# Splitting the transposes of the middle activation over two row tiles, in a TensorE program without its loop, in a fused pair of grouped-convolution blocks

## The edit

TensorE's program is written out for all steps where it had a loop over images; the other engines keep theirs. In `out_part`, each transpose of a 128-channel by 112-pixel tile of `mid_sb` becomes two, one of channels 0 to 63 (rows 0 to 63 of the array) and one of channels 64 to 127 (rows 64 to 127), each against a 64 x 64 block of the identity, issued in turn for two different banks. The order of the banks is crossed, so that the two row tiles never write one bank at a time; before the third and the fourth round TensorE waits, on a new semaphore, for the end of its own first and second round. The transposes of the input (`transposes`) and those of `mid_part` stay whole.

```diff
--- before.py
+++ after.py
@@ -52,6 +52,10 @@
 
 
 C1_BANK = (4, 6)
+
+
+CROSSED = ((0, 1), (2, 3), (1, 0), (3, 2))
+HALF = P // 2
 
 
 
@@ -145,6 +149,7 @@
         q_moved = [[sem(f"q{n}_moved_{slot}") for slot in range(2)] for n in range(LAYERS)]
         mid_filled = sem("mid_filled")
         mid_ready = sem("mid_ready")
+        o_half = sem("o_half")
         o_filled = sem("o_filled")
         o_ready = sem("o_ready")
         stored = [[sem(f"stored_{s}_{part}") for part in range(2)] for s in range(2)]
@@ -318,7 +323,7 @@
                         tr.then_inc(mid_filled, 1)
 
             def out_part(s, u, i, part, free):
-                uz, slot = (u - LAG_OUT) % UNITS, (u - LAG_OUT) % 2
+                z, uz, slot = s - LAG_OUT, (u - LAG_OUT) % UNITS, (u - LAG_OUT) % 2
                 if part == 0:
                     pe.wait_ge(q_moved[1][slot], Q_DMAS * (halved(s, u, i, LAG_OUT) + 1))
                 if free is not None:
@@ -335,13 +340,18 @@
                         rows = slice(QUAD * r, QUAD * (r + 1))
                         pe.matmul(ps[0:TILE, r, P * t:P * (t + 1)], q_sb[1][rows, slot, cut], w2_sb[rows, 1, :],
                                   start=False, stop=False, skip_group_check=True)
-                for r in range(CHUNKS):
+                for k, cs in enumerate(CROSSED):
+                    if k >= 2:
+
+                        pe.wait_ge(o_half, 4 * z + 2 * part + k - 1)
                     for t in range(n):
                         cut = slice(TILE * (first + t), TILE * (first + t + 1))
-                        tr = pe.matmul(ps[0:TILE, r, P * t:P * (t + 1)], mid_sb[:, uz, r, cut], ident_sb[:, :],
-                                       start=False, stop=True, is_transpose=True, skip_group_check=True)
-                    if r % 2 == 1:
-                        tr.then_inc(o_filled, 1)
+                        for h, c in enumerate(cs):
+                            rows = slice(HALF * h, HALF * (h + 1))
+                            tr = pe.matmul(ps[0:TILE, c, P * t + HALF * h:P * t + HALF * (h + 1)],
+                                           mid_sb[rows, uz, c, cut], ident_sb[rows, rows],
+                                           start=False, stop=True, is_transpose=True, skip_group_check=True)
+                    tr.then_inc(o_half if k < 2 else o_filled, 1)
 
             def step(s, u, i):
 
@@ -383,7 +393,9 @@
                     conv1(0, 1, xt_sb, (xt_ready, 4 * s + 4), None)
 
             pe.wait_ge(params_loaded, 16 * 2)
-            run_steps(pe, step, 0, IMAGES, TOTAL - 1 + LAG_OUT)
+
+            for s in range(TOTAL + LAG_OUT):
+                step(s, s % UNITS, s // UNITS)
 
         @block.scalar
         def _(act):
```

## What the kernel has to compute

```python
def _L0_conv_ref(x, w1, b1, bn1_*, dw_w, dw_b, bn2_*, bn3_*, w2, b2, bn4_*):   # _L1_conv_ref is the same
    EPS = 0.001
    G = 8
    def bn(x, gamma, beta, mean, var):
        return gamma * (x - mean) * jax.lax.rsqrt(var + EPS) + beta
    def group_conv1x1(x, w, b):
        xg = x.reshape(n, h, wd, g, c // g)
        return jnp.einsum('nhwgc,gcd->nhwgd', xg, w).reshape(n, h, wd, -1) + b
    def channel_shuffle(x, g):
        return x.reshape(n, h, w, g, c // g).transpose(0, 1, 2, 4, 3).reshape(n, h, w, c)
    h = group_conv1x1(x, w1, b1)                       # 512 -> 128 channels, 8 groups
    h = jax.nn.relu(bn(h, bn1_g, bn1_b, bn1_m, bn1_v))
    h = channel_shuffle(h, G)
    h = bn(depthwise3x3(h, dw_w, dw_b), bn2_g, bn2_b, bn2_m, bn2_v)
    h = bn(h, bn3_g, bn3_b, bn3_m, bn3_v)
    h = bn(group_conv1x1(h, w2, b2), bn4_g, bn4_b, bn4_m, bn4_v)   # 128 -> 512
    return jax.nn.relu(x + h)

def reference(x, ...):        # x: (32, 56, 56, 512) float32
    x = _L0_conv_ref(x, ...)
    x = _L1_conv_ref(x, ...)
    return x
```

## Baseline

| | |
|---|---|
| measured time, median of 3 | 2179.09 us (2177.63 to 2180.6) |
| the profiled execution: time, span | 2179.11 us, 2177.3 us |
| TensorE matmuls busy | 2113.1 us, 97% of the span |
| VectorE busy | 1976.9 us, 91% |
| ScalarE busy | 1716.3 us, 79% |
| DMA | 236 GB/s mean; queue q1 85.6% of 16 engines' span |
| share of TensorE in the chain that ended last | 94%; line 341 alone 19% |
| mean of one evacuation of `out_sb` by ScalarE, line 437 | 914 ns, 512 of them |
| granted TensorE clock, mean | 0.99 |

### One profiled run, no edit

How to read it: one execution, slowest core, us unless ns; L and a number is a source line. 1 busy time by engine, 2 the same in 40 slices (tenths; PEclk the granted TensorE clock), 3 DMA queues, 4 the chain that set the end, 5 groups by cost and what they waited for, 6 DMA issues and landing times.

```text
span 2177.3 us, 67542 instructions
## 1 busy us (share of the span) xinstructions
PE 2113.1 (97%) x26146; PEld 1584.5 (73%) x26146; DVE 1976.9 (91%) x2135; ACT 1716.3 (79%) x2307; POOL 6.9 (0%) x9
## 2 busy tenths in 40 slices
PE   4899999999999999999999999999999999999996
PEld 2677777777777777777777777777777777777765
DVE  5899999999999999999999999999999999999993
ACT  2788888888888888888888888888888888888864
POOL 1000000000000000000000000000000000000000
PEclk7999999999999999999999999999999999999999
DMA  4589889899898898889889888889889899899854
GB/s 112 156 249 252 242 246 250 242 245 250 242 246 249 243 246 250 243 244 250 243 245 249 243 245 249 242 246 249 243 246 248 243 247 248 243 247 249 244 174 156
DMA packets 259739, 514.60 MB, mean 236 GB/s; under 512 B 25984, under 2 KB 26240, under 8 KB 259712
## 3 DMA queue, kind: packets, MB, share of 16 engines
q1 hardware_dynamic: 259712, 514.22, 85.6%
HBM read 205.84 MB, written 205.52 MB: 189 GB/s over the span
## 4 chain that ended last, share of the span: by engine, by line
PE 94%; DVE 2%; ACT 1%; DMA 1%; SPq 1%; issue 0%; ACTq 0%; DVEq 0%
PE ps L341 19%; PE ps L314 17%; PE ps L292 17%; PE ps L282 15%; PE ps L306 10%; PE ps L336 9%; PE ps L329 5%; PE ps L310 2%; DVE acc_sb L599 1%; DMA q_sb<-acc_sb 1%; ACT out_sb L437 1%; SPq L212 1%; DMA x_sb<-x 0%; ACT mid_sb L426 0%; PE ps L269 0%
## 5 line engine op out<-in xcount | busy, mean ns | idle before, releaser
L599 DVE SCALAR_TENSOR_TENSOR acc_sb<-h_sb,taps_sb,acc_sb 128x784 f32<-128x784 f32 x2048 | 1952.6, 1028 | 154.3 <-ACT h_sb L406 147.1
L437 ACT ACTIVATE out_sb<-ps 112x1024 f32<-112x1024 f32 (+1 forms) x512 | 441.5, 914 | 233.5 <-PE ps L341 233.5
L426 ACT ACTIVATE mid_sb<-ps 128x896 f32<-128x896 f32 (+1 forms) x512 | 394.2, 822 | 137.0 <-PE ps L314 137.0
L341 PE MATMUL ps<-ident_sb,mid_sb 128*112 128x128 f32 x3584 | 447.9, 277 | 0.0
L314 PEld LDWEIGHTS ps<-ident_sb,x_sb 112*128 112x128 f32 x3584 | 347.3, 142 | 104.2 <-issue 104.2
L341 PEld LDWEIGHTS ps<-ident_sb,mid_sb 128*112 128x112 f32 x3584 | 385.3, 134 | 33.7 <-issue 0.2
L314 PE MATMUL ps<-ident_sb,x_sb 112*128 112x112 f32 x3584 | 401.1, 264 | 0.0
L396 ACT COPY xt_sb<-ps 128x896 f32<-128x896 f32 (+1 forms) x512 | 392.8, 829 | 9.6 <-PE ps L282 9.2
L282 PE MATMUL ps<-ident_sb,x_sb 112*128 112x112 f32 x3584 | 388.1, 260 | 10.6 <-DMA x_sb<-x 8.4
L282 PEld LDWEIGHTS ps<-ident_sb,x_sb 112*128 112x128 f32 x3584 | 358.7, 142 | 14.4 <-issue 12.7
L406 ACT ACTIVATE h_sb<-ps,shift_c 128x448 f32<-128x448 f32 (+1 forms) x512 | 273.8, 586 | 53.4 <-PE ps L292 34.3
(11 more groups left out here) (61 smaller groups left out, 160.5 us busy)
## 6 DMA issues: line engine op xcount, KB each, us to landing
x_sb<-x SPq DMA_DIRECT2D x128, 896.0 KB, 6.0
out<-out_sb SPq DMA_DIRECT2D x128, 896.0 KB, 4.9
q_sb<-acc_sb SPq DMA_DIRECT2D x1024, 98.0 KB, 4.5
x_sb<-x SPq DMA_DIRECT2D x128, 672.0 KB, 5.7
out<-out_sb SPq DMA_DIRECT2D x128, 672.0 KB, 4.0
out_sb<-w SPq DMA_DIRECT2D x1, 128.0 KB, 5.7
ident_sb<-ident SPq DMA_DIRECT2D x1, 64.0 KB, 2.5
out_sb<-w SPq DMA_DIRECT2D x4, 16.0 KB, 4.3
```

The costliest lines, as they stand in the source:

```text
L341: tr = pe.matmul(ps[0:TILE, r, P * t:P * (t + 1)], mid_sb[:, uz, r, cut], ident_sb[:, :], start=False, stop=True, is_transpose=True, skip_ ...
L426: nc.scalar.activation(mid_sb[:, uw, 2 * pair:2 * pair + 2, a:b], ps[:, 2 * pair:2 * pair + 2, 0:b - a], ACT.Relu).then_inc(mid_ready, 1)
L437: nc.scalar.activation(dst.rearrange("p t (r c) -> p r t c", c=P), src, ACT.Relu).then_inc(o_ready, 1)
L599: nc.vector.scalar_tensor_tensor(out=total, in0=window, scalar=taps_sb[:, n, k:k + 1], in1=total, op0=ALU.mult, op1=ALU.add).then_inc(taps ...
```

## Timing with the edit

The kernel now needs 3.8% less time.

The changed kernel takes 2097.86 us (median; 2091.27 to 2098.76) against 2179.85 us before: the ratio is 0.9617, with a 95% interval of 0.9598 to 0.9635. That is 82 us less. The profiled execution took 2091.27 us.

The account below looks back on a forecast made before the run. TensorE was taken as the limit, down to VectorE's floor near 2040 us. Per step, 1.11 us saved less 0.2 us of waits and 0.1 us of evacuation left 0.8 us, 104 us over 128 steps: 2075 us, between 2040 and 2150.

Parts of the forecast that it names:

- TensorE is the limit, so the step shrinks until VectorE fills it: Middle of the run: TensorE, busy all 500 us, sets the 16.33 us step; its savings shorten it down to 15.24 us.
- The floor of VectorE: Middle of the run: VectorE's work allows no step below 15.24 us, a time near 2040 us.
- a pair costs 76 ns, 28 of them 2.13 us, and the new waits 0.2 us: Split transposes of a step: 28 pairs of halves take 2.13 us, 1.11 us less; new waits return 0.2 us.
- the waits cost about 50 to 130 ns per part: TensorE's new waits: 355 ns to finish and reload, against 304 or 228 ns of the round between; 0.2 us per step.
- ScalarE's later release costs 0.1 us per step: Evacuation: ScalarE gets banks 0 and 1 only after the third round, holding up the middle stage 0.1 us per step.
- The sum: Whole kernel: savings less waits and evacuation leave 0.8 us per step, 128 times, 104 us, so 2075 us.
- the written-out program changes nothing: TensorE's program without its loop: no gain that the rows show, as TensorE has no idle time there to be won.
- the weight loads set the pace of halves, 2280 us: Split transposes: 134 ns per pair, 3.75 us for 28, step 0.8 us longer, about 2280 us; chance 0.10 for slower.

## Review

### Why the forecast came out right, and which of its terms didn't

**Main cause.** Each transpose of 128 moving columns was split into two of 64 that run side by side on two row tiles. The 28 transposes of a step took 3.24 us before and take 2.01 us now; 1.23 us over 128 steps are 157 us. That two tiles work at once, and not the shorter instruction, makes the gain: with the same instructions all put on the lower row tile (which leaves the upper 64 channels out) the groups took 3.42 us, the step 16.58 us, and the kernel 2228.0 us, 2% more than before the change. On one tile a half begins every 55 to 60 ns, on two tiles a pair does, and a whole transpose of 128 columns took 1.79/16 = 112 ns. The banks, the order, the waits and the sizes were the same in both, so only the second row tile is left to explain the difference. The Trainium skill, page "TensorEngine Tiling (Array Packing)", section "Key Properties", says that different tiles can execute weight loads and matmuls in parallel. By that rule, the trace agrees: 10 halves begun after 0.31 us on two tiles, 5 on one.

**Where the other half went.** 82 us of the 157 us arrived. Most of the rest is a wait for ScalarE, which must evacuate the four PSUM banks before the middle stage writes them again: counted from the start of the group ahead of it, the first matmul into the banks came 0.30 us (mean of two alternating steps) and 0.14 us later than before the change, 0.44 us per step or 56 us. Some 0.05 us of the 0.44 is no wait, since that group itself takes 1.68 us behind the split transposes where it took 1.63. With each evacuation cut to the lower 64 of every 128 channels (546 ns each on average instead of 915) both waits were gone, the step fell from 15.54 to 15.16 us and the time to 2042.59 us, 55 us less. The other 19 us: single longer steps take some 5; the last five steps give no gain, which leaves out 4, and the last 70 us took some 5 longer than before; and the profiled execution that these come from, at 2091.27 us, was itself 6.6 us below the median.

**The step "TensorE is the limit, so the step shrinks until VectorE fills it".** The limit was right, and the step fell from 16.33 to 15.54 us; but it was ScalarE's evacuation that stopped it there, not VectorE. The floor of VectorE was put at 15.24 us and was too high: with the evacuation halved VectorE ran 16 instructions per step without a gap at a step of 15.16 us, busy 497.12 of 500 us. TensorE's own work was 15.15 us by then, so which of the two set that step stays open. The floor had been worked out from a busy share, which held a little more than back-to-back work needs.

**The step "a pair costs 76 ns, 28 of them 2.13 us, and the new waits 0.2 us".** The mechanism was right and the size too high: 2.33 us forecast, 2.01 us measured. I had added 10 ns to the pace of a half because two row tiles would hide less of the weight load than four do. They don't: a pair begins every 55 to 60 ns, with its weight loads of 112 columns just ahead. 28 such pairs are some 1.6 us; the other 0.4 us lie in the waits (0.16 us) and in the starts and ends of the two groups, for which the sum had no term. So the pace of the pairs alone was missed by more than the total shows.

**The step "the waits cost about 50 to 130 ns per part".** Right: against the steady pace, the halves around the wait came some 0.05 us late in the part of four tiles and some 0.11 us late in the part of three. The crossed order puts a whole round of other banks between a round and the one that must wait for it; with each swap right after its own round a wait cost 0.23 us more, four times per step, and the kernel took 2157.14 us, so 59 of the 82 us were gone, although the evacuation then held nothing up.

**The step "ScalarE's later release costs 0.1 us per step".** The term that was mis-sized: the wait measured 0.39 us, 0.25 in the first part and 0.14 in the second (0.44 with the 0.05 us above). ScalarE in the first part, before the change and after it:

```profile
1006.00 1.94 ACT L437 ACTIVATE out_sb<-ps 112x1024 f32<-112x1024 f32 x2 [0.72 <-PE ps L341]
```

```profile
1008.23 0.95 ACT L428 ACTIVATE acc_sb<-h_sb,taps_sb 128x784 f32<-128x784 f32 x1
1009.74 1.94 ACT L449 ACTIVATE out_sb<-ps 112x1024 f32<-112x1024 f32 x2 [0.56 <-PE ps L351]
```

Before, ScalarE started on banks 0 and 1 1.12 us after TensorE began its transposes (at 1004.88 us), and the two evacuations ended 3.06 us after it, while TensorE's own work until the next write of the banks took 3.42 us (1.79 and 1.63). That left 0.36 us of slack. After, ScalarE starts 1.07 us after the group began (at 1008.67 us), having been idle for 0.56 us; the two evacuations end 3.01 us after the group began, and line 311 starts at 3.07 us, where TensorE's own work, 1.09 and 1.68 us, would have let it start at 2.77 us. I had given the price of the slack in round figures and hadn't laid these two chains side by side, though the trace of before held both. Nor is it a later release in absolute terms: counted from the start of the group ScalarE starts as early as before, and it is TensorE's stretch that got 0.65 us shorter. Whether a release after half of the short group would win the wait back wasn't run.

**The sum.** 0.8 us per step were forecast and 0.79 us came. That they agree so closely is luck: the transposes were cheaper by 0.3 us than forecast and the evacuation dearer by 0.3 us, and the two misses cancelled. The time was 23 us above the forecast of 2075 us mostly because not all 128 steps get the gain: some twelve steps were longer than the others by 0.1 to 1.0 us, about 5 us together, and the last 70 us took some 5 us longer than before.

**The step "the written-out program changes nothing".** Right: with it alone the kernel took 2179.03 us, a ratio of 0.9995 (0.9986 to 1.0005).

**The rival "the weight loads set the pace of halves, 2280 us".** It didn't happen: a pair began every 55 to 60 ns, not every 134. The Trainium skill, page "TensorE: Matmul & The Clock Gate", section "LDWEIGHTS (loading the stationary operand)", gives a load as its columns divided by 1.2, in ns; an estimate by that page is 93 ns for 112 columns. By that rule, the trace disagrees: one row tile began a load of 112 columns and a matmul every 55 to 60 ns, so the measurement decides.

### What to carry to other kernels

Where TensorE is the limit and transposes of float32 tiles take much of it, cutting each into two halves of the contraction on two row tiles can pay: here the 28 transposes of a step went from 3.24 to 2.01 us, waits included, with the two tiles kept on different banks at any time. Order the rounds so that a whole round of other banks lies between one and its swap; with the swap right behind its round, 59 of the 82 us were gone. Before counting it, lay the time until the next write of the same banks beside the evacuation chain, from the instant that the engine is told of the first bank: what TensorE saves beyond that slack is turned into a wait.

### What the runs showed of the hardware that I had not expected

- Row tiles seem not to keep to the order of issue. With three or four halves of the lower tile issued ahead of those of the upper one, the halves still began two at a time (4 after 0.14 us, where one tile alone had begun 2), and the groups took 1.16 and 0.95 us against 1.09 and 0.92. The trace doesn't name the tile of a matmul, so that the second of each two was an upper one is inferred from these counts.
- A weight load of 112 columns fits into the 55 to 60 ns that a half holds its row tile.
- With less slack, late transfers show. In the chain of waits of the changed kernel around 440 us stand:

```profile
440.41 6.99 DMA q_sb<-acc_sb
...
447.45 0.50 PE ps L334 x3
```

  This transfer took 6.99 us where the median is 4.5 us, and the step was 16.24 instead of 15.50 us. The loading of instructions doesn't by itself make such steps: the kernel with each swap right after its own round loaded as many (234 packets) and, after its first two, had steps of 16.09 or 16.10 us until the last few; but its longer step also left more slack, in which a late transfer could hide. What made the transfer late stays open.
- TensorE's clock fell in the last 70 us of the changed kernel, where TensorE was busy 14.00 and 10.90 of 20 us (window, length, PE, PEld, DVE, ACT, POOL, clock, DMA):

```profile
2040.00:2060.00 20.00, 14.00 (x228) 10.77 (x226) 14.36 (x15) 10.28 (x13) 0.00 (x0) 0.75 0.49 153
2060.00:2080.00 20.00, 10.90 (x188) 9.52 (x188) 3.52 (x4) 3.78 (x5) 0.00 (x0) 0.59 0.47 150
```

  Between 1.2 and 2.4 GHz, 0.59 is a stretch mostly at the lower level. The kernel before was granted 0.91 and 0.81 in its last two windows of 20 us. Counted back six steps by the first group of transposes of each, the rest of the span took 82.9 us (from 2006.57 us on) against 78.1 us before (from 2099.21 us on), so some 5 us are lost there. How much of that is the clock and how much is waiting isn't shown.
